# Paired self-attention with a mixture-of-experts router: three pieces of the side work put at other places of the loop over pairs

### What is the reference?

```python
xn = _rmsnorm(x, gamma1)
q = _rope((xn @ q_w + q_b)..., theta); k = _rope((xn @ k_w + k_b)..., theta); v = xn @ v_w + v_b
scores = jnp.einsum('bhqd,bhkd->bhqk', q, k) * scale
scores = jnp.where(causal, scores, -jnp.inf)
attn = jax.nn.softmax(scores, axis=-1)
ctx = jnp.einsum('bhqk,bhkd->bhqd', attn, v)
attn_out = ctx @ o_w + o_b + xn
an = _rmsnorm(attn_out, gamma2)
shared = jax.nn.gelu(an @ sh_w1 + sh_b1, approximate=False) @ sh_w2 + sh_b2
logits = an @ router_w + router_b
aff = jax.nn.softmax(logits, axis=-1)
topv, topi = jax.lax.top_k(aff, K_ACT)
gates = jnp.sum(jax.nn.one_hot(topi, E_R) * topv[..., None], axis=-2)
h = jax.nn.gelu(jnp.einsum('bsd,edh->besh', an, re_w1) + re_b1[None, :, None, :], approximate=False)
routed = jnp.einsum('bse,besh,ehd->bsd', gates, h, re_w2) + jnp.einsum('bse,ed->bsd', gates, re_b2)
return shared + routed + an + attn_out
```

### What was edited?

In the places above, n = G mod 8 for pair G:

- Router exponentials: ACT's go from the end of place 3 to place 4. The logits are stored negated, with their lowest value per token, so the exponential takes bias and scale -1 itself, in four instructions for one; DVE's copy and subtraction go.
- The choice is cut in two: max_index and the cast of its indices ("top") stay in place 4; the comparisons that make one-hot rows and gates ("choose") go to place 5, ahead of the second half of q and k.
- Rank sums go from the early part of place 5 to its late part, so DVE reads them in place 6; the slot bases go from place 5 to 6. Scatters per pair change in pairs 26 and 28, and in pairs 30 and 31 they stand behind the normalisation of the odd step.
- From pair 20 on, even steps (128 x 512) are normalised by ACT in four instructions of 128 x 128 rather than by POOL in one.
- Around pair 0 the second half is filled after the scores of pair 1, and a memset that joined two counts goes.

```diff
+        EVEN_ON_ACT = 5 * PPG // 2
-        EARLY_PIECE = {3: "turn", 5: "rank", 7: "pick"}
-        NEXT_PIECE = {5: "base"}
+        EARLY_PIECE = {3: "turn", 7: "pick"}
+        NEXT_PIECE = {6: "base"}
+        LATE_PIECE = {5: "rank"}
...
-        SCATTER_AT = {22: 3, 23: 3, 24: 3, 25: 3, 26: 3, 27: 2, 28: 3, 29: 4, 30: 6, 31: 6}
+        SCATTER_AT = {22: 3, 23: 3, 24: 3, 25: 3, 26: 2, 27: 2, 28: 4, 29: 4, 30: 6, 31: 6}
...
             def pair_step(G):          # POOL
                 g, n = divmod(G, PPG)
-                if G < PAIRS:
+                if G < EVEN_ON_ACT:
                     normalised_probs(2 * G)
...
-                for i in scatters(G):
-                    scatter(i)
+                if G < 30:
+                    for i in scatters(G):
+                        scatter(i)
                 if G < PAIRS:
                     normalised_probs(2 * G + 1)
+                if G >= 30:
+                    for i in scatters(G):
+                        scatter(i)
...
                 if piece == "router":  # ACT
-                    act.wait_ge(m_st, 13 * g + 3)
-                    tiles = slice(g * TPG, (g + 1) * TPG)
-                    act.activation(lg[:, tiles, :], lg[:, tiles, :], ACT.Exp).then_inc(m_ex, 1)
+                    act.wait_ge(spare_place(("logits", g))[3], spare_count(("logits", g)) + 1)
+                    for n in range(g * TPG, (g + 1) * TPG):
+                        last = act.activation(lg[:, n, :], lg[:, n, :], ACT.Exp, bias=lowest[:, n:n + 1], scale=-1.0)
+                    last.then_inc(m_ex, 1)
...
                     exps(2 * G, (0, 1))
+                if n == 4 and 1 <= g < NG:
+                    finish("router", g - 1, None)
...
-                if n == 3 and 1 <= g < NG:
-                    finish("router", g - 1, None)
+                if EVEN_ON_ACT <= G < PAIRS:
+                    act.wait_ge(c_ri, 2 * G + 1)
+                    for r in range(2):
+                        for mm in range(2):
+                            c = 2 * r + mm
+                            last = act.activation(Pc[:, 2 * G % 4, r, mm, 0:128], Pc[:, 2 * G % 4, r, mm, 0:128], ACT.Copy,
+                                                  scale=rinv[:, 2 * G % 4, c:c + 1])
+                    last.then_inc(c_pe, 1)
...
-                if piece == "logits":  # DVE
-                    dve.wait_ge(spare_place(("logits", g))[3], spare_count(("logits", g)) + 1)
-                    nc.vector.tensor_copy(hold[:, :], lmax[:, g * TPG:g * TPG + 1]).then_inc(m_st, 1)
-                    dve.wait_ge(m_st, n0 + 2)
-                    nc.vector.tensor_tensor(lg[:, tiles, :], lg[:, tiles, :], lmax[:, tiles].unsqueeze(2).to_broadcast([128, TPG, E]),
-                                            ALU.subtract).then_inc(m_st, 1)
...
-                if piece == "choose":
+                if piece == "top":
                     dve.wait_ge(m_st, n0 + 7)
                     for i in range(g * TPG, (g + 1) * TPG):
                         last = nc.vector.max_index(topi[:, i, :], top[:, i, :], lg[:, i, :])
                     last.then_inc(m_st, 1)
                     dve.wait_ge(m_st, n0 + 8)
                     nc.vector.tensor_copy(topf[:, tiles, :], topi[:, tiles, :]).then_inc(m_st, 1)
+                if piece == "choose":
                     dve.wait_ge(m_st, n0 + 9)
...
                 if n == 4 and 1 <= g < NG:
                     finish("router", g - 1)
-                for step in halves[1:]:
-                    read_spare(step)
+                if n == 5 and 1 <= g < NG:
+                    finish("choose", g - 1)
+                if G:
+                    for step in halves[1:]:
+                        read_spare(step)
                 if G < PAIRS:
                     inverted(2 * G + 1)
                 if n == 4 and 1 <= g < NG:
-                    finish("choose", g - 1)
+                    finish("top", g - 1)
...
             def turn_even(G):          # PE
-                pe.wait_ge(c_pn, 2 * G + 1)
+                if G < EVEN_ON_ACT:
+                    pe.wait_ge(c_pn, 2 * G + 1)
+                else:
+                    pe.wait_ge(c_pe, G - EVEN_ON_ACT + 1)
```

More of the change, by code:

```diff
@@ L200, in program @@
         lg = shared([128, NT, E])
-        lmax = shared([128, NT])
+        lowest = shared([128, NT])
         lsum = shared([128, NT])
@@ L354, in program @@
         c_pn = sem("self_probs_normalised")
+        c_pe = sem("self_even_probs_normalised_by_scalar_engine")
         s_qr = [sem(f"halves_placed{i}") for i in range(2)]
@@ L490, in late_pieces @@
             outs = [("out", 0, g - 1)] if g >= 1 and n == 0 else []
-            return outs + ([("out", 1, NG - 1)] if G == PAIRS else [])
+            return outs + piece_of(LATE_PIECE, G) + ([("out", 1, NG - 1)] if G == PAIRS else [])
         def v_fill(G):
@@ L553, in program @@
                         for x in early_pieces(G) + next_pieces(G) + v_fill(G) + mid_pieces(G) + late_pieces(G)]
-        SPARE_BASE = len(SPARE_FIRST)
         SECOND_BASE = len(SECONDS)
@@ L560, in spare_count @@
         def spare_count(step):
-            return SECOND_BASE + SECOND_ITEMS.index(step) if in_second(step) else SPARE_BASE + FIRST_ITEMS.index(step)
+            return SECOND_BASE + SECOND_ITEMS.index(step) if in_second(step) else FIRST_ITEMS.index(step)
         def spare_place(step):
             n = spare_count(step)
-            return (bank[3], y_fill, n + 1, y_read) if in_second(step) else (bank[7], s_xd, n + 1 - SPARE_BASE, s_xu)
+            return (bank[3], y_fill, n + 1, y_read) if in_second(step) else (bank[7], s_xd, n + 1, s_xu)
         PICKED = spare_count(("pick", NG - 2)) + 1
-        SPARE_ALL = SPARE_BASE + len(FIRST_ITEMS)
+        SPARE_ALL = len(FIRST_ITEMS)
         SECOND_ALL = SECOND_BASE + len(SECOND_ITEMS)
@@ L1659, in scaled @@
                 last.then_inc(s_xnr, 1)
-            dve.wait_ge(x_read, len(FILLS))
-            nc.vector.memset(hold[:, :], 0.0).then_inc(s_xu, SPARE_BASE)
             def read_spare(step):
@@ L1678, in read_spare @@
                     tiles = slice(step[1] * TPG, (step[1] + 1) * TPG)
-                    nc.vector.tensor_tensor(lg[:, tiles, :], src[:, 0:TPG * E].rearrange("p (t e) -> p t e", e=E),
-                                            rbb[:, :].unsqueeze(1).to_broadcast([128, TPG, E]), ALU.add).then_inc(m_st, 1)
+                    nc.vector.scalar_tensor_tensor(lg[:, tiles, :], src[:, 0:TPG * E].rearrange("p (t e) -> p t e", e=E), -1.0,
+                                                   rbb[:, :].unsqueeze(1).to_broadcast([128, TPG, E]), ALU.mult, ALU.subtract)\
+                        .then_inc(m_st, 1)
                     dve.wait_ge(m_st, 13 * step[1] + 1)
-                    last = nc.vector.tensor_reduce(out=lmax[:, tiles], in_=lg[:, tiles, :], axis=mybir.AxisListType.X, op=ALU.max)
+                    last = nc.vector.tensor_reduce(out=lowest[:, tiles], in_=lg[:, tiles, :], axis=mybir.AxisListType.X, op=ALU.min)
                 if step[0] == "rank":
@@ L1731, in finish @@
                     scaled(g)
-                if piece == "logits":
-                    dve.wait_ge(spare_place(("logits", g))[3], spare_count(("logits", g)) + 1)
-                    nc.vector.tensor_copy(hold[:, :], lmax[:, g * TPG:g * TPG + 1]).then_inc(m_st, 1)
-                    dve.wait_ge(m_st, n0 + 2)
-                    nc.vector.tensor_tensor(lg[:, tiles, :], lg[:, tiles, :], lmax[:, tiles].unsqueeze(2).to_broadcast([128, TPG, E]),
-                                            ALU.subtract).then_inc(m_st, 1)
                 if piece == "router":
                     dve.wait_ge(m_ex, g + 1)
-                    nc.vector.reduce_sum(lsum[:, tiles], lg[:, tiles, :], mybir.AxisListType.X).then_inc(m_st, 1)
+                    nc.vector.reduce_sum(lsum[:, tiles], lg[:, tiles, :], mybir.AxisListType.X).then_inc(m_st, 3)
                     dve.wait_ge(m_st, n0 + 4)
@@ L1843, in pair_step @@
                 for step in early_pieces(G):
-                    if step[0] in ("rank", "pick"):
+                    if step[0] == "pick":
                         read_spare(step)
@@ L1864, in pair_step @@
                         read_spare(step)
-                    if step[0] == "logits":
-                        finish(*step)
                 if G + 1 < PAIRS:
@@ L1869, in pair_step @@
                     self_max(2 * G + 3)
+                if G == 0:
+                    read_spare(halves[1])
                 if G == PAIRS:
@@ L1918, in _ @@
                     read_spare((OWN[k], NG - 1))
-                if OWN.get(k) in ("scale", "logits", "router", "choose"):
+                if OWN.get(k) == "choose":
+                    finish("top", NG - 1)
+                if OWN.get(k) in ("scale", "router", "choose"):
                     finish(OWN[k], NG - 1)
@@ L2317, in fill_spare @@
                 dst, filled, count, read = spare_place(step)
```

(16 more changed lines are left out.)

### What does the profiler show before the change?

The page is one execution under the profiler, slowest core; times in us unless marked ns, Lnnn a source line. Parts: engine busy times, 40 slices in busy tenths (PEclk is TensorE's granted clock), DMA queues, the critical chain, the costliest instruction groups (busy, mean ns, idle before and its releaser), DMA issues.

```text
span 881.7 us, 17192 instructions
## 1 busy us (share of the span) xinstructions
PE 789.3 (90%) x5325; PEld 541.6 (61%) x5325; DVE 665.9 (76%) x2386; ACT 586.9 (67%) x1461; POOL 557.7 (63%) x630
## 2 busy tenths in 40 slices
PE   5899999999789999999889999799799777989994
PEld 2344444444466767776557787577567565888763
DVE  3788888887888988889768868767966662464687
ACT  3578778875489999998457757666554745455343
POOL 4889888887761333333568768558488867464562
PEclk9899999999979999999989999899799968999997
DMA  8300000000024111000222322122222235255112
GB/s 239 113 1 1 0 1 0 1 1 0 1 68 125 55 55 44 2 2 7 61 57 71 73 64 58 48 68 51 51 65 69 64 106 160 83 182 156 43 41 61
DMA packets 57851, 51.88 MB, mean 59 GB/s; under 512 B 11586, under 2 KB 43042, under 8 KB 57762
## 3 DMA queue, kind: packets, MB, share of 16 engines
q1 hardware_dynamic: 55394, 46.05, 19.0%
q0 software_dynamic: 2304, 4.72, 1.9%
q10 hardware_dynamic: 64, 0.02, 0.0%
HBM read 21.66 MB, written 12.32 MB: 39 GB/s over the span
## 4 chain that ended last, share of the span: by engine, by line
PE 55%; POOL 16%; DVE 14%; issue 8%; ACT 7%; ACTq 0%; POOLq 0%; DVEq 0%; another core or an unknown queue 0%
PE psum L2102 5%; PE psum L2130 5%; PE psum L2269 5%; DVE area L1511 4%; PE psum L2426 4%; PE psum L2119 4%; PE psum L2152 3%; PE psum L2328 3%; PE psum L2406 3%; PE psum L2474 3%; POOL area L884 3%; POOL slot_in L963 3%; POOL area L970 3%; PE psum L1986 2%; PE psum L2135 2%
## 5 line engine op out<-in xcount | busy, mean ns | idle before, releaser
L1282 ACT ACTIVATE area<-area,negmax 128x128 f32<-128x128 f32 (+1 forms) x256 | 113.0, 447 | 91.7 <-DVE negmax L1511 84.2
L970 POOL TENSOR_TENSOR area<-area,rinv 128x512 f32<-128x512 f32 x64 | 94.1, 1471 | 72.7 <-DVE rinv L1830 71.6
L1131 ACT ACTIVATE area<-area,negmax 128x256 f32<-128x256 f32 x256 | 108.8, 505 | 0.0
L1511 DVE CUSTOM_DVE_ANT_0 area<-psum,area 128x256 f32<-128x256 f32 x256 | 93.2, 420 | 18.2 <-PE psum L2087 17.5
L1497 DVE SCALAR_TENSOR_TENSOR area<-psum,ccol,cs 128x1024 f32<-128x1024 f32 x64 | 82.0, 1281 | 24.2 <-PE psum L2130 23.8
L1511 DVE CUSTOM_DVE_ANT_0 area<-psum,maskc 128x128 f32<-128x128 f32 (+1 forms) x256 | 73.7, 353 | 17.1 <-PE psum L2152 16.9
L2102 PE MATMUL psum<-ident,area 128*128 128x128 f32 x512 | 71.5, 280 | 8.7 <-DVE area L1553 7.3
L2130 PE MATMUL psum<-area,qkw 128*128 128x512 f32 x128 | 71.2, 640 | 7.8 <-DVE area L1497 4.7
L2102 PEld LDWEIGHTS psum<-ident,area 128*128 128x128 f32 x512 | 57.4, 143 | 18.2 <-issue 11.2
L2269 PE MATMUL psum<-area 128*128 128x512 f32 x128 | 63.6, 600 | 1.0
L775 POOL TENSOR_TENSOR ve<-mv,eps_o 128x2 f32<-128x2 f32 x8 | 1.6, 197 | 92.6 <-DVE mv L1479 92.6
(11 more groups left out here) (317 smaller groups left out, 2105.3 us busy)
## 6 DMA issues: line engine op xcount, KB each, us to landing
area<-area SPq DMA_DIRECT2D x256, 64.0 KB
slot_out<-area SPq DMA_DIRECT2D x17, 256.0 KB
area<-slot_in SPq DMA_DIRECT2D x8, 512.0 KB, 3.9
slot_in<-gate SPq DMA_DIRECT2D x5, 768.0 KB, 4.7
area<-in_L_ffn_re_w SPq DMA_DIRECT2D x14, 256.0 KB
area<-in_mask_BxSxS_ik SPq DMA_DIRECT2D x8, 256.0 KB, 3.5
area<-in_L_attn_W SPq DMA_DIRECT2D x5, 256.0 KB, 6.2
area<-in_x SPq DMA_DIRECT2D x4, 256.0 KB, 3.4
```

The costliest lines, as they stand in the source:

```text
L970: pool.tensor_tensor(p4, p4, rinv[:, u % 4, 0:4].unsqueeze(2).to_broadcast([128, 4, w]), ALU.mult).then_inc(c_pn, 1)
L1131: last = act.activation(P[:, n % 4, r, mm, :], P[:, n % 4, r, mm, :], ACT.Exp, bias=negmax[:, n % 4, r, mm:mm + 1], scale=-1.0)
L1282: last = act.activation(Pc[:, u % 4, r, mm, 0:w], Pc[:, u % 4, r, mm, 0:w], ACT.Exp, bias=negmax[:, u % 4, r, mm:mm + 1], scale=-1.0, accu ...
L1511: return nc.vector.tensor_tensor_reduce(out=dst, in0=scores, in1=mask, scale=scale, scalar=HIGHEST, op0=ALU.add, op1=ALU.min, accum_out=low)
```

### How fast was the old version?

| what | before |
|---|---|
| median of 3 runs | 879.64 us (879.52 to 879.66) |
| the profiled execution, its time and its span | 883.49 us, 881.7 us |
| busy PE, DVE, ACT, POOL | 90%, 76%, 67%, 63% of the span |
| share of the chain that ended last | PE 55%, POOL 16%, DVE 14%, issue 8%, ACT 7% |
| POOL's busy time from 680 to 710 us | 25.72 of 30 us |
| PE's busy time from 500 to 530, and from 620 to 650 us | 30.00 and 24.62 of 30 us |
| granted TensorE clock in the same two stretches | 1.00 and 0.83 |

### What happened to the run time?

The kernel now needs 1.5% less time.

The changed kernel takes 867.54 us (median of 4 runs, 863.75 to 868.85) against 879.65 us before: 12.1 us less, ratio 0.9847, 95% interval 0.9807 to 0.9887. The forecast was 869.5 us, 861 to 878.

What follows compares the result with a forecast made beforehand. Bound by PE in undisturbed pairs, DVE in pairs 12, 20 and 28, POOL in the last pairs. Terms 6 + 7 + 4 - 3 - 3 = 11 us less, 10 taken: 869.5 us, range 861 to 878.

Steps and rivals of the forecast that it cites:

- the cut choice: Pairs 12, 20 and 28, DVE-bound: splitting the choice over two pairs, each with about 1 us slack, gains 6 us.
- Even steps taken from POOL: Some seven POOL-bound pairs of the twelve: taking the even step from POOL saves 1.04 us per pair, 7 us.
- ACT's passes: Four passes of at most 0.40 us, 1.6 us per pair, just ahead of the transposes: about 3 us lost in all.
- odd steps ahead of the scatters: Pairs 30 and 31: PE runs at its own pace, 4 us gained, if the scatters themselves do not become the end.
- Not all of it carried to the end: End of the pairs: nearly all of the 11 us reaches the end, since the expert stage begins there; 10 taken.
- Late bases in pair 22: Pair 22: first scatter waits for slot bases made in the same pair and holds the odd step back, about 3 us lost.
- The rival to it: POOL stalls 6 us each in pairs 22 and 30, ACT costs 1 us in twelve pairs, gains halved: 884 us; slower 0.11.

### Why was the prediction right in its total, and where it missed?

The time fell by 12.1 us, from 879.65 to 867.54, where 10 were forecast. The main cause is the one given first, the cut choice, with 8.6 us. That the total fits is in part luck: the choice was put too low, the last pairs were put at 4 us and gave nothing, and one term was missing.

- **The main cause: the cut choice.** The prediction said that DVE's long choice stands ahead of the row maxima of the next pair, that spreading it over two pairs lets PE go on, and put this at 2 us in each of three groups, 6 us. With the choice, its exponentials, ranks and bases put back in their old places and all else kept, the kernel took 877.67 us against 869.08 us beside it, 8.6 us; in its trace 6.5 us of that are found around pairs 12 and 20. The mechanism was right in pair 12: PE's wait went from 5.95 us to 2.05 us, and back to 5.94 us with the choice in one piece. The size was low there. The wait alone gave back 3.9 us (3.0 net of two new small waits), as all that follows the cast of the indices went from ahead of the minima, 3.8 us of DVE's time (550.31 to 554.09). Behind the 6 us of idle PE the granted clock fell to a mean of 0.85 in the stretch, behind the 2 us it stayed at 1.00 in five traces of six, which gave 2.1 us of matmul time. From pair 11 to 14 the whole gain is 4.7 us.
- **What that term had wrong.** The prediction said that the cut takes no more than a copy and a subtraction from DVE. It took 2.1 us more: the three comparisons, which took 2.76 us while POOL multiplied, took 0.67 us at the new place beside an idle POOL. It said that pairs 20 and 28 are like pair 12. In pair 20 PE's wait of 4.87 us stood ahead of the rank sums instead, and went when these were put later, 4.8 us from pair 19 to 22. For the third group nothing is found: from pair 22 to the end the trace with the choice in one piece takes 227.9 us and that of the whole change 227.7.
- **Even steps taken from POOL.** Forecast: 7 us gained in POOL-bound pairs, 3 us lost to ACT's passes, 4 net. With POOL normalising all steps again the kernel took 873.56 us, 4.5 us slower than the whole change by the medians, with intervals that touch. The trace backs 3.1 us of it, between pairs 22 and 28 (58.8 and 61.9 us). ACT's passes cost almost nothing directly: 12 x 4 passes of 0.40 us put 0.6 us of waiting on PE in all. So the gain was put too high and the cost too high, and the two errors cancelled.
- **The step that failed: odd steps ahead of the scatters.** The prediction gave 4 us for PE running pairs 30 and 31 at its own pace once the odd step no longer stood behind six scatters. With the old order put back the kernel took 866.48 us, no slower. In its trace PE waits 4.6 us for POOL, in that of the change 4.8 us for ACT: while POOL issues its run of indirect DMAs, ACT and DVE take up PE's results only about when the run ends (ACT 4.5 us and DVE 4.3 us late in the changed kernel). The prediction took scatters to hold back only what stands behind them on POOL; they hold back other engines as well.
- **Not all of it carried to the end.** The prediction took nearly all of the gain to reach the end. In the profiles the changed kernel leads by 19.6 us at pair 28 and by 14.6 us at the end: from pair 28 to 31 it takes 35.9 us against 32.1, and from there on 133.0 against 131.8. Two more traces of the same code there have 35.0 and 32.7 us from pair 28 to 31, so how much is lost there varies.
- **Late bases in pair 22.** Forecast: 3 us lost, since the first scatter waits for bases made in the same pair and holds the odd step back. From the odd transposes of pair 21 to those of 22 it took 8.4 us before and 10.7 us after, 2.3 us. The size was near, the path mostly another. The first scatter did wait 2.8 us for the bases, but PE then waited only 0.4 us for POOL's odd step; it had waited 1.3 us until DVE had added the bases and 0.8 us for an instruction that stands behind the bases on DVE.
- **Missing: the start.** The prediction left pair 0 out of its sum. The way from the first scores to the first odd transposes went from 13.4 to 11.8 us. PE's 2.1 us wait for the memset went, but its waits there are 3.5 us in all, before and after; the same 52 matmuls took 9.93 us at a mean clock of 0.75 before and 8.26 us at 0.94 after, and that is the gain. With the old order and the memset put back it is 13.5 us again. Another 2.0 us of the profile's lead were there before pair 0, in code that the change does not touch, and are not explained here: the first scores come at 438.44 us before and between 435.10 and 436.72 us in seven traces after.
- **The rival to it,** a slower kernel at 884 us through 6 us stalls of POOL in pairs 22 and 30 and 1 us of ACT in each of twelve pairs. In pair 22 the loss was 2.3 us in all, and ACT's passes put 0.6 us of waiting on PE; at pair 30 no run tells the late rank sums apart. The 884 us do not follow from its terms either: half of 17 us gained against 12 + 12 us lost gives 895 us.

### What carries over to other kernels?

A long piece of side work on an engine that is busy for most of a step (DVE 6.38 of 7.20 us in pair 11) can cost twice when it stands in one place: the wait that it makes for the matmuls (3.0 us net in pair 12), and the lower clock behind that wait (2.1 us); so cut it at a point where it can pause, put what the next step needs between the parts, and price both. Look too at what the other engines do at either place, as the same comparisons took four times as long beside POOL's multiplications. Before taking an instruction out of one queue's way, look which other engine stands still in the same moment, as the wait may only change its name. And where a kernel's runs differ by 8 us, lay the traces side by side by one repeated instruction; that tells 2 us apart where the times do not. Do it with two traces of one kernel first, as here one stretch of the same code varied by 3.2 us.

### What did the runs show of the hardware?

Three comparisons of 128x124 float32 on DVE (two operands) took 0.27 to 0.33 us each when no multiplication ran on POOL. Where one began while POOL ran a multiplication it took 1.29 to 1.34 us and ended 0.14 us behind POOL's end; so it was in both kernels with the choice in one piece, for two groups each. The cast of the indices took 1.34 to 1.35 us beside such a multiplication and 0.18 to 0.22 us elsewhere. DVE's masked minima did not mind: 0.28 us each beside a multiplication from 547.01 to 548.28 us, and the same without one.

Waits whose releaser the profile cannot name came in every trace at the run of scatters (indirect DMAs issued by POOL) of pair 30, or of pair 31 where all twelve stand there, and ended about when the run did. ACT was released 1.4 us after the last of six scatters in the kernel before (737.47, then 738.87), 1.3 us after it in the changed one (722.07, then 723.35), and 2.4 us after it with twelve scatters in a row (736.33, then 738.68), where the wait grew to 9.7 us. The end of the run is not a strict border: with POOL normalising all steps, and with the old order around pair 0, ACT was released 0.1 us before it, and with the choice in one piece 1.5 us before it. PE is held too: in those three traces it stood still for 5.2, 5.2 and 4.0 us at the same place with no releaser in sight, and with twelve scatters it issued matmuls one to three at a time with gaps of 0.2 to 1.3 us between them. Moving the scatters moved the wait, so they cause it; by which path is open, as the traces do not show whether a semaphore update, a write or the supply of instructions was held. Nor does every run of scatters do it: with the change, six scatters from 728.74 to 736.07 us let ACT through at 731.52.

The Trainium skill says in "Perfetto Trace Analysis", section "Summary: the profiler window per engine type", that for TensorE the end is estimated and the travel of the semaphore update is not in the window, and for indirect DMAs from GpSimd only the making of descriptors is. The trace agrees with the first in so far as transposes that the timeline ends at 718.54 us (717.88 + 0.66) release ACT only at 723.35, a hold that no bar shows; whether the update itself was under way so long the trace does not tell. No run here shows the second.
